# G made over 64 rows from B = a1ᵀ·Wq and scaled keys, in place of 128 rows from Wq and T2

**Profiler page.** How to read it: one execution, slowest core, us unless ns; L and a number is a source line. 1 busy time by engine, 2 the same in 40 slices (tenths; PEclk the granted TensorE clock), 3 DMA queues, 4 the chain that set the end, 5 groups by cost and what they waited for, 6 DMA issues and landing times.

```text
span 475.9 us, 6437 instructions
## 1 busy us (share of the span) xinstructions
PE 459.1 (96%) x2202; PEld 223.6 (47%) x2202; DVE 331.1 (70%) x505; ACT 262.5 (55%) x351; POOL 253.6 (53%) x276
## 2 busy tenths in 40 slices
PE   8969999988999999999998999999999999999997
PEld 5725278633444444444443444444444444444444
DVE  1656799683699777888987877776644677776232
ACT  3575976734537545458663576666661676665000
POOL 0000002256777556877997489977453577776000
PEclk9989999999999999999999999999999999999999
DMA  8985032663667796567778000000577000000111
GB/s 271 421 353 242 0 91 88 185 175 61 134 137 170 164 222 137 120 154 167 148 149 157 3 0 1 1 1 1 121 161 183 22 1 1 1 1 1 66 44 68
DMA packets 89902, 52.64 MB, mean 111 GB/s; under 512 B 81552, under 2 KB 82064, under 8 KB 88464
## 3 DMA queue, kind: packets, MB, share of 16 engines
q1 hardware_dynamic: 89584, 52.10, 41.8%
q10 hardware_dynamic: 288, 0.16, 0.2%
HBM read 28.13 MB, written 4.19 MB: 68 GB/s over the span
## 4 chain that ended last, share of the span: by engine, by line
PE 77%; ACT 7%; DMA 6%; POOL 3%; SPq 2%; issue 2%; DVE 2%; POOLq 0%; ACTq 0%; DVEq 0%
PE psum L1609 28%; PE psum L1638 16%; PE psum L1574 13%; PE psum L1589 13%; PE psum L1536 4%; DMA v_region<-in_wo 4%; ACT g_region L842 2%; DMA v_region<-x_rows 2%; PE psum L1486 2%; ACT v_region L864 1%; ACT g_region L902 1%; ACT work L886 1%; POOL x_rows L710 1%; ACT x_parts L897 1%; PE psum L1566 1%
## 5 line engine op out<-in xcount | busy, mean ns | idle before, releaser
L1609 PE MATMUL psum<-v_region,g_region 128*128 128x512 f16 x544 | 123.3, 379 | 1.8 <-DMA v_region<-x_rows 1.1
L1589 PE MATMUL psum<-v_region,work 128*128 (+1 forms) x384 | 85.3, 379 | 1.8 <-DMA work<-spare 1.8
L1609 PEld LDWEIGHTS psum<-v_region,g_region 128*128 128x128 f16 x544 | 53.1, 98 | 66.5 <-issue 2.8
L1574 PE MATMUL psum<-g_region,work 128*128 (+1 forms) x360 | 80.2, 379 | 2.7 <-DVE row_inv L1245 1.4
L1589 PEld LDWEIGHTS psum<-v_region,work 128*128 128x128 f16 x384 | 37.4, 98 | 47.6 <-DMA work<-spare 2.3
L1574 PEld LDWEIGHTS psum<-g_region,work 128*128 128x128 f16 x360 | 35.1, 98 | 45.8 <-issue 2.4
L1638 PE MATMUL psum<-g_region,v_region 128*128 128x512 f16 (+1 forms) x246 | 56.2, 360 | 0.0
L692 POOL TENSOR_TENSOR spare<-work,spare 128x1024 f16<-128x1024 f32 x16 | 34.1, 2130 | 16.2 <-ACT spare L916 16.1
L1405 DVE TENSOR_TENSOR psum<-psum,down_row 128x512 f32<-128x512 f32 x15 | 10.5, 699 | 39.5 <-PE psum L1638 39.5
L916 ACT ACTIVATE spare<-work 128x1024 f16<-128x1024 f32 x16 | 16.9, 1056 | 34.2 <-POOL work L698 30.9
L1638 PEld LDWEIGHTS psum<-g_region,v_region 128*128 128x128 f16 x246 | 24.1, 98 | 24.5
(11 more groups left out here) (151 smaller groups left out, 780.4 us busy)
## 6 DMA issues: line engine op xcount, KB each, us to landing
work<-in_wffn SPq DMA_DIRECT2D x15, 512.0 KB, 4.6
x_res<-in_wq SPq DMA_DIRECT2D x4, 1024.0 KB, 17.2
out<-spare SPq DMA_DIRECT2D x15, 256.0 KB, 2.0
g_region<-in_wkcq SPq DMA_DIRECT2D x4, 768.0 KB, 15.4
v_region<-in_wo SPq DMA_DIRECT2D x3, 1024.0 KB, 15.2
x_res<-in_x SPq DMA_DIRECT2D x3, 1024.0 KB, 5.4
g_region<-in_wqr SPq DMA_DIRECT2D x4, 384.0 KB, 14.1
g_region<-in_wkckv SPq DMA_DIRECT2D x1, 1024.0 KB, 6.7
```

Source lines behind the costliest of these rows:

```text
L1574: last = nc.tensor.matmul(scores_ps(k)[:, n * 512:(n + 1) * 512], xt[:, m, sx, c, :], g_at(sy, c, b, n), start=c == 0 and sx + sy == 0, st ...
L1589: last = nc.tensor.matmul(out_ps(k), pt[:, m, sx, q, :], v_at(q, sy, b), start=q == 0 and sx + sy == 0, stop=q == PAIRS - 1 and sx == 1)
L1609: last = nc.tensor.matmul(ps, blocks(w, c), operand(o, sx, c), start=begin and c == 0 and (sx, w) == terms[0], stop=end and c == 1 and (sx ...
```

**Timings so far.**

| | us |
|---|---|
| median of three runs | 478.31 (476.23 to 479.21) |
| the profiled execution | 477.67 |
| its span on the core | 475.9 |
| TensorE busy (matmul) | 459.1, 96% of the span |
| VectorE busy | 331.1, 70% |
| ScalarE busy | 262.5, 55% |
| GpSimd busy | 253.6, 53% |
| granted TensorE clock, mean | 0.996 |

**Task.**

```python
q_hk = (hidden_q @ Wq.T).reshape(b, s, H, K)                 # H=16, K=128, hidden_q is 512 wide
q_big = jnp.einsum('bshk,hkq->bshq', q_hk, w_kc_q)           # 384 wide
kv_rope = kv_c * cos[None] + _rotate_half(kv_c) * sin[None]  # 4 batches x 64 keys, 128 wide
q_r = jnp.einsum('bshq,hqr->bhsr', q_big, W_qr)              # R=64
k_r = jnp.einsum('bld,hdr->bhlr', kv_rope, W_kr)
scores = jnp.einsum('bhsr,bhlr->bhsl', q_r, k_r)
attn = jax.nn.softmax(scores, axis=-1)
ctx_c = jnp.einsum('bhsl,bld->bhsd', attn, kv_rope)
ctx_lat = jnp.einsum('bhsd,hkd->bshk', ctx_c, w_kc_kv)
out = ctx_lat.reshape(b, s, H * K) @ Wo.T
x = x + tanh(g_xattn) * out(layernorm(x)); x = x + tanh(g_ffn) * ffn(layernorm(x))
```

**Change tried.** B_h = a1_hᵀ · Wq_h (64 x 512) is made first, and G_h = B_hᵀ · kr_hᵀ then contracts 64 rows. Two heads lie in the two halves of the 128 rows, and products for them follow each other. T2 is gone. a1 is made whole before V's drains begin, with its 128 x 128 pair blocks turned by products with an identity matrix that is loaded. The four slots of B stand between V's slots 5 to 7, VectorE copies a1, its transpose and B to SBUF, and ScalarE squares B for the bound. G's scale is applied to the keys in SBUF ahead of G, so G's drains are a plain copy and a plain subtraction. V's slots 10 to 13 are placed among G's, 14 and 15 behind G. For slots 13 to 15 ScalarE writes a float32 copy as well and GpSimd makes the remainder. In the load queue, all keys' weights stand in front of wo, and wq in front of the small parameters. The loads of x wait on B in place of G, five row tiles are normalised in the first batch instead of four, and the order in which later row tiles are prepared changes.

```diff
+ROWS_OF_PERIOD = {0: (3,), 1: (4,), 3: (5,), 4: (6,), 5: (7, 8)}
+ROWS_OF_PERIOD.update({t: (t + LAG,) for t in range(6, NT - LAG)})
...
+B_SLOTS = PAIRS // 2
+V_AFTER_G = {0: 10, 3: 11, 6: 12, 9: 13}
+V_ON_POOL = (13, 14, 15)
+V_TAIL = (14, 15)
+ROWS_IN_PREPARATION = {7: 0, 10: 1, 12: 2}
+LN_BATCHES = ((0, 5), (5, 8), (8, 12), (12, 16))
...
 
 
-        order = ["kr0", "kr1", "u0", "u1", "u2", "a1_0", "u3", "t2_0", "t2_1"]
-        order += [f"v{v}" for v in range(PAIRS - 1)] + ["a1_1", f"v{PAIRS - 1}", "t2_2", "t2_3"]
-        order += [f"v{v}" for v in range(PAIRS, 2 * PAIRS)] + [f"g{h}" for h in range(H)]
+        order = ["kr0", "kr1", "u0", "u1", "u2", "u3", "a1_0", "a1t0", "v0", "v1", "v2", "v3", "v4", "v5",
+                 "b0", "b1", "v6", "b2", "b3", "v7", "v8", "v9"]
+        for n in range(H):
+            order += [f"g{n}"] + ([f"v{V_AFTER_G[n]}"] if n in V_AFTER_G else [])
+        order += [f"v{v}" for v in V_TAIL]
...
+            sp.dma_start(ident, ident_d).then_inc(ident_loaded, 16)
             for g, (h0, h1) in enumerate(WO_PARTS):
                 sp.dma_start(wo[:, h0:h1], wo_d[:, h0:h1]).then_inc(wo_loaded[g], 16)
-            load_keys(2)
-            load_keys(3)
+            for g in range(4):
+                sp.dma_start(wq[:, 4 * g:4 * g + 4], wq_d[:, 4 * g:4 * g + 4]).then_inc(wq_loaded[g], 16)
...
+            sp.wait_ge(b_filled, 1)
             for t in range(TPB):
-                sp.wait_ge(g_filled, t + 1)
                 sp.dma_start(x_tile(t), x_d[:, t, :]).then_inc(first_x_loaded[t], 16)
             def load_batch(g):
-                sp.wait_ge(g_filled, 4 * g + 4)
+                sp.wait_ge(b_filled, g + 1)
                 sp.dma_start(x_res[:, TPB * g:TPB * g + TPB], x_d[:, TPB * g:TPB * g + TPB]).then_inc(x_loaded[g], 16)
...
-            load_batch(1)
-            transpose_rows(0)
-            transpose_rows(1)
-            load_batch(2)
-            load_batch(3)
+            for g in range(1, B):
+                load_batch(g)
+            for n in range(3):
+                transpose_rows(n)
+            sp.wait_ge(g_filled, H)
+            sp.wait_ge(v_tail_ready, len(V_ON_POOL))
             load_piece(0, wait=False)
             load_piece(1, wait=False)
-            transpose_rows(2)
...
+            def second_part_of_v(v):
+                k = V_ON_POOL.index(v)
+                pool.wait_ge(v_hi_ready, v + 1)
+                pool.wait_ge(v_tail_scaled, k + 1)
+                if v in V_TAIL:
+                    pool.wait_ge(v_filled, 2 * PAIRS)
+                nc.gpsimd.tensor_tensor(v_part(1, v), v_tail_row(v), v_part(0, v), ALU.subtract) \
+                    .then_inc(v_tail_ready, 1)
+
+            pool.wait_ge(kr_scaled, 2)
+            normalisation(X, *ln_batch(0))
             second_part_of_rows(0, 0)
+            second_part_of_v(13)
             second_part_of_rows(1, 1)
-
             second_part_of_rows(2, 0)
+            for v in V_TAIL:
+                second_part_of_v(v)
             second_part_of_rows(3, 1)
...
+            def squares_of_b(k):
+
+                act.wait_ge(b_copied, k + 1)
+                act.wait_ge(squares_ready, squared[0])
+                nc.scalar.activation(junk[:, 0:2 * D], bt[:, 2 * k:2 * k + 2].rearrange("p q n -> p (q n)"), ACT.Square,
+                                     accum_out=part_sum[:, squared[0]:squared[0] + 1]).then_inc(squares_ready, 1)
+                squared[0] += 1
...
             act.wait_ge(v_scales_ready, 1)
-            for v in range(PAIRS):
+            for v in range(6):
                 first_part_of_v(v)
-            squares_of(wq, wq_loaded, WQ_PARTS, 0)
-            squares_of(wq, wq_loaded, WQ_PARTS, 1)
-            copy_t2(2)
-            copy_t2(3)
-            for v in range(PAIRS, 2 * PAIRS):
-                first_part_of_v(v)
-                if v in (PAIRS + 1, PAIRS + 3):
...
@@ -896,16 +941,27 @@
                 act.wait_ge(xn_ready, n + 1)
                 nc.scalar.activation(x_rows[m][:, 0:D], xn[m], ACT.Copy).then_inc(x_hi_ready, 1)
 
-            act.wait_ge(g_scales_ready, 1)
+            for v in range(7, 10):
+                first_part_of_v(v)
+
+            def copy_of_v(v):
+                nc.scalar.activation(v_tail_row(v), slot_of("v", v), ACT.Copy, scale=s1("v_up")) \
+                    .then_inc(v_tail_scaled, 1)
+
             for h in range(H):
                 act.wait_ge(g_filled, h + 1)
-                nc.scalar.activation(g_all[:, 0, :, :, h * L:(h + 1) * L].rearrange("p c b l -> p (c b) l"),
-                                     slot_of("g", h).rearrange("p (m l) -> p m l", l=L),
-                                     ACT.Copy, scale=s1("g_up")).then_inc(g_hi_ready, 1)
-                if h in (H - 6, H - 4, H - 2):
+                nc.scalar.activation(g_part(0, h), g_slot(h), ACT.Copy).then_inc(g_hi_ready, 1)
+                if h in V_AFTER_G:
+                    first_part_of_v(V_AFTER_G[h])
+                    if V_AFTER_G[h] in V_ON_POOL:
+                        copy_of_v(V_AFTER_G[h])
+                if h in ROWS_IN_PREPARATION:
                     act.wait_ge(ln_ready, 1)
-                    t = (h - H + 6) // 2
+                    t = ROWS_IN_PREPARATION[h]
                     rows(t, t, t % 2, fresh=t < 2)
+            for v in V_TAIL:
+                first_part_of_v(v)
...
-            max_of_u(2)
+            for k in range(2):
+                dve.wait_ge(kr_copied, k + 1)
+                nc.vector.tensor_reduce(kr_max[:, k:k + 1], krt[:, 4 * k:4 * k + 4, :].rearrange("p q n -> p (q n)"),
+                                        AX.X, ALU.max, apply_absolute_value=True).then_inc(kr_maxed, 1)
...
+            nc.vector.tensor_copy(u_chunk(3), slot_of("u", 3)).then_inc(u_copied, 1)
             max_of_u(3)
             max_of_four(0)
             for k in range(2):
-                dve.wait_ge(t2_filled, k + 1)
-                nc.vector.tensor_copy(t2[:, k * 1024:(k + 1) * 1024], slot_of("t2_", k)).then_inc(t2_copied, 1)
+                dve.wait_ge(a1_filled, k + 1)
+                nc.vector.tensor_copy(a1[:, 4 * k:4 * k + 4].rearrange("p q k -> p (q k)"),
+                                      slot_of("a1_", 0)[:, k * 512:(k + 1) * 512]).then_inc(a1_copied, 1)
             dve.wait_ge(max_shared, 1)
-            fold_bound(0)
+            fold_bound(0, DK)
+            dve.wait_ge(a1t_filled, 1)
+            nc.vector.tensor_copy(a1t.rearrange("p q r -> p (q r)"), slot_of("a1t", 0)).then_inc(a1t_copied, 1)
             sum_of_parts(1, 0, len(WO_PARTS))
             dve.wait_ge(max_shared, 2)
             fold_scales(0, "v_up", v_scales_ready)
...
+            dve.wait_ge(kr_maxed, 2)
+            nc.vector.tensor_reduce(tens_max[:, 2:3], kr_max[:, :], AX.X, ALU.max).then_inc(tensor_max, 1)
...
+            def first_statistics(t):
+                dve.wait_ge(first_x_loaded[t], 16)
+                x_statistics(t)
+
+            def copy_b(k):
+                dve.wait_ge(b_filled, k + 1)
+                nc.vector.tensor_copy(bt[:, 2 * k:2 * k + 2].rearrange("p q n -> p (q n)"), slot_of("b", k)) \
+                    .then_inc(b_copied, 1)
+
+            def scale_keys(k):
+                kr_half = krt[:, 4 * k:4 * k + 4, :].rearrange("p q n -> p (q n)")
+                nc.vector.tensor_scalar(kr_half, kr_half, s1("g_up"), None, ALU.mult).then_inc(kr_scaled, 1)
+
+            for v in range(6):
+                second_part_of_v(v)
+            copy_b(0)
+            copy_b(1)
+            second_part_of_v(6)
+            copy_b(2)
+            copy_b(3)
+            first_statistics(0)
+            first_statistics(1)
+            sum_of_parts(3, len(WO_PARTS), len(WO_PARTS) + B_SLOTS)
+            first_statistics(2)
+            dve.wait_ge(max_shared, 3)
+            fold_bound(2, R)
+            fold_scales(2, "g_up", g_scales_ready)
+            scale_keys(0)
+            second_part_of_v(7)
+            scale_keys(1)
+            second_part_of_v(8)
+            first_statistics(3)
+            dve.wait_ge(x_loaded[1], 16)
+            x_statistics(TPB)
+            second_part_of_v(9)
+            nc.vector.tensor_scalar(s1("exp_scale"), s1("t1"), 1.0 / X_SCALE, None, ALU.mult) \
+                .then_inc(exp_scale_ready, 1)
+            dve.wait_ge(tanh_ready, 2)
+            step(nc.vector.tensor_tensor(s1("attn_gain"), s1("tanh_x"), s1("v_down"), ALU.mult))
+
             for h in range(H):
                 dve.wait_ge(g_hi_ready, h + 1)
-                nc.vector.scalar_tensor_tensor(
-                    out=g_all[:, 1, :, :, h * L:(h + 1) * L].rearrange("p c b l -> p (c b) l"),
-                    in0=slot_of("g", h).rearrange("p (m l) -> p m l", l=L), scalar=s1("g_up"),
-                    in1=g_all[:, 0, :, :, h * L:(h + 1) * L].rearrange("p c b l -> p (c b) l"),
-                    op0=ALU.mult, op1=ALU.subtract).then_inc(g_lo_ready, 1)
-                if 2 <= h < 2 + TPB:
```

(216 more changed lines are left out.)

80 lines of the change are left out of this document (26 added, 54 removed).

**Outcome.** Slower: a run takes 0.88% more time than it did.

The changed kernel took 482.82 us (median of 6 runs, 480.68 to 484.17) against 478.47 us (6 runs) for the kernel before, measured beside it: a ratio of 1.0088, 95% interval 1.0057 to 1.0118. It is slower, by about 4.3 us. The forecast was 473.5 us. The span of the profiled execution grew from 475.9 to 481.6 us.

The account below looks back on a forecast made before the run. TensorE was taken to bound the preparation, ScalarE G's stage. TensorE's 6.5 us less, against later wo loads, put the first scores' second half near 87 instead of 92.58 us: net gain about 5 us, 473.5 us, range 469.5 to 478.

Parts of the forecast that it names:

- TensorE's restart, forecast 4 us later: Before V's drains: V's scales and TensorE's restart at 32.6 us come 4 us later, wo's 5.7 us delay partly hidden behind squares.
- From the restart to G, forecast about 20 us: Preparation on TensorE: six V slots and B take about 20 us from the restart, so G begins near 57 us.
- G drained near 86 us, by 27.5 us of ScalarE passes: G's stage: ScalarE limits, with 21 passes of 1.1 us and three row tiles of 0.8 + 0.6 us.
- TensorE's work, 6.5 us less: Preparation: G's 28.1 and T2's 4.0 us go; G at 16.0, B at 7.6 and a1's turning under 2 us come.
- A full loop behind the preparation, so that the end moves by as much: After the preparation: a full TensorE loop follows, so a shorter preparation should move the end by as much.
- The slower case named in the forecast: TensorE gaps between G's groups lower its clock, G's products run at half speed, wo's wait grows: 482 us; over 1% slower 0.08.

**Why the prediction was wrong.**

The forecast was a gain of 5 us, and the change lost 4.3. Its account of TensorE's work was right in kind, its account of what the loads and the other engines would do to TensorE was not.

**The main cause of the measured loss: three companions of the new G cost more than G saved.** They are the order of the loads (the keys' weights of all heads in front of wo), the new order in which later row tiles are prepared, and the statistics of two row tiles that VectorE makes just as G begins. With all three undone the kernel took 477.63 us instead of 482.82, level with the kernel before (ratio 1.0010, 0.9986 to 1.0033, where the changed kernel has 1.0088, 1.0057 to 1.0118). One at a time, the old row order gave 479.61 us, the loads and half of a1 put back 480.43, and the statistics a few slots later 480.73; the ratios of these single steps overlap with the changed kernel's, so which of them is the largest is not settled by the times.

The largest delay on the timeline is that of the loads. V's scale needs the squares of all of wo, so it came 5.7 us later, and TensorE restarted at 38.19 us instead of 32.59. The kernel before with that load order alone took 484.22 against 477.65 us, 6.6 us more. In the changed kernel a1 is finished during the wait, which pays back 3.5 of the 5.6 us.

**Where the forecast missed, term by term:**

- *TensorE's restart, forecast 4 us later.* It was 5.6. The forecast took 5.7 us for the loads, rightly, and then let ScalarE's squares of wo hide part of it. They hid nothing: the third of the five squares waits for its load in both kernels, the last two follow at once in both, and so all of them moved with the load.
- *From the restart to G, forecast about 20 us.* It took 21.7 (38.19 to 59.84), with V's first two slots behind the restart largely at half clock (6.32 us for 16 instructions, against 3.65 for 16 at the full clock) and a wait of 1.61 us for the scaled keys, which the forecast did not have. G began at 59.84 us, not at 57.
- *G drained near 86 us, by 27.5 us of ScalarE passes.* This is the step that failed. (The sum itself, 57 plus 27.5, gives 84.5.) From the first G to the last remainder it took 34.2 us (59.84 to 94.08). ScalarE's passes were sized well, 26.2 us busy in that stretch, but the sum of one engine is a bound only if that engine never waits. TensorE was busy there for 29.8 us and VectorE for 28.1, so three engines with nearly the same load handed PSUM slots to each other, and every late hand-over counted. For its first 12 us the stage hung on VectorE, busy for 11.34 with remainders, statistics and scaled keys, while ScalarE was busy for 5.16; then ScalarE was the full one, 18.92 of 20 us. TensorE's waits in the stage were 4.5 us, 2.2 of them for a remainder of V behind the statistics. With the statistics moved back it took 2.0 us less from the first G to the first scores, 31.9 instead of 33.9. Of that, 1.5 us is a fall of TensorE's clock behind the wait: with the loads and half of a1 put back the wait was the same, the granted clock stayed at 1.00 over 60 to 72 us (0.86 in the changed kernel), and the stretch took 32.4 us. From the restart to the first scores the changed kernel took 55.5 us against 56.6 before, where the forecast counted on a saving of several us.
- *TensorE's work, 6.5 us less.* G measured 17.7 us for a forecast of 16.0, with one of its slots at the lower clock (2.08 us instead of 1.13), B 7.2 for 7.6, turning a1 2.1. But V rose from 30.4 to 33.1 us, so G, T2, V, B and the turning went from 62.5 to 60.1 us, 2.4 less instead of 6.5. Most of V's rise is the clock: the changed kernel spent 3.4 us of V's 33.1 on the lower clock (V took 29.7 with the loads and half of a1 put back, where none of it ran slowly), the kernel before 1.7 (7.07 us for 24 instructions against 5.37). The last 1 us goes with V standing in single slots among G's: alone a slot takes 1.94 us, in a row of four 1.77. The form itself kept its promise: products in alternate row halves overlap. The Trainium skill, "TensorEngine Tiling (Array Packing)", section "Key Properties", says that different tiles can execute in parallel; the trace agrees, with 17.7 us for 128 instructions over 64 rows against 28.1 us for 128 of the same width over 128 rows.
- *A full loop behind the preparation, so that the end moves by as much.* It doesn't hold in either direction. The new order of row tiles cost three waits, 2.1 us in sum, in the loop over the row tiles, a term that the forecast put at nothing; with the old order the waits were gone. And an earlier loop isn't an earlier end: with loads, row order and statistics all put right TensorE's last long block of attention products began 1.45 us ahead of the kernel before, and 0.2 us of that reached the network, since the last tile's transposing DMA landed after 5.6 us instead of 4.7 and the 24 products behind it took 7.04 us instead of 5.35.
- *The slower case named in the forecast* had 482 us, for clock falls between G's groups and a longer wait for wo. The time came close, and both mechanisms are there, the clock in small: one fall in G's stage, behind a wait of 2.19 us for VectorE. The closeness is in part luck, as the case had nothing of the late rows in the loop. The chance of 0.08 stood for slower by over 1%; the measured 0.9% lies in the band within 1%, which had 0.45. What was too narrow is the range, which ended at 478 us although 2.36 MB were put in front of the load that everything waits for.

That the new form of G, freed of its company, makes the kernel faster than the kernel before was not shown: the best that was measured is level with it.

ScalarE's passes show how the scale's move pays a little: G's drains took 1.02 us each without a scale operand, V's 1.11 with one. The Trainium skill, "ScalarE: Activation LUTs", section "What ACT_TABLE_LOAD costs", puts about 93 ns on each such pointer operand; the trace agrees, with 0.09 us.

**What to carry to other kernels.**

Before a load is moved forward, find what the load behind it gates, and price the delay there in full. When TensorE's work in a stage is cut, draw up the stage slot by slot for all engines that share its slots: a sum over one engine misses the stretches where another is full, and the waits between engines of nearly equal load. And a gain early in a kernel counts only as far as the next wait for something that doesn't get faster with it, here a DMA at the hand-over to the network; look for it before counting on the end. A change that brings several reorderings along is best tried one by one: here the three that came with G took more than it gave.

**What the runs showed of the hardware.**

The clock of TensorE made small waits dearer. The 24 products of the last tile's attention took 5.35 us behind waits of 1.54, 1.83 and 2.48 us, at a granted clock of 1.00, and 6.94 to 7.04 us behind waits of 2.49, 2.65 and 2.85 us, with a mean granted clock of 0.76 to 0.79 over the 7 or 8 us around them. Two waits of the same length, 2.48 and 2.49 us, came out on either side. A wait of 2.2 us at G's third slot was followed by a fall of the granted clock in the changed kernel (0.64 over 68 to 72 us) and by none in the kernel with the loads and half of a1 put back, where the same form ran 1.13 us a slot behind it. So the same wait costs about 1.6 us more or nothing. The Trainium skill, "TensorE: Matmul & The Clock Gate", section "What you observe", reports of the rise of the clock under sustained matmuls that its moment varies from run to run; no run here shows that directly, since each kernel was profiled once, and the falls here show the two outcomes, not their frequency.
